# Tokens laid out for 32x32 block transposes, with evened first slots and float32 sums on GpSimd

**Trace summary.** How to read it: one execution, slowest core, us unless ns; L and a number is a source line. 1 busy time by engine, 2 the same in 40 slices (tenths; PEclk the granted TensorE clock), 3 DMA queues, 4 the chain that set the end, 5 groups by cost and what they waited for, 6 DMA issues and landing times.

```text
span 878.5 us, 16830 instructions; the slowest of 8 cores (873.8 to 878.5 us)
## 1 busy us (share of the span) xinstructions
PE 813.0 (93%) x5225; PEld 441.2 (50%) x5290; DVE 412.5 (47%) x724; ACT 607.7 (69%) x1286; POOL 137.1 (16%) x108
## 2 busy tenths in 40 slices
PE   3389989999999999999999999999999999998986
PEld 2244525464655546464554546464555546453554
DVE  3332425455454646445454645445454645343544
ACT  1277686778777777777777777777777777778501
POOL 1000021121203021121203012121203012121230
PEclk9779998999999999999999999999999999999998
DMA  9769140240414343140423333051333313011102
GB/s 174 139 135 199 33 118 16 25 155 2 121 60 73 109 73 109 27 142 13 111 71 73 109 67 115 15 135 34 85 97 73 109 25 109 1 57 41 65 33 96
DMA packets 44611, 71.24 MB, mean 81 GB/s; under 512 B 31856, under 2 KB 33264, under 8 KB 39920
## 3 DMA queue, kind: packets, MB, share of 16 engines
q1 hardware_dynamic: 42480, 62.97, 25.3%
q0 software_dynamic: 2048, 7.21, 5.2%
HBM read 49.33 MB, written 16.78 MB: 75 GB/s over the span
## 4 chain that ended last, share of the span: by engine, by line
PE 86%; DMA 5%; issue 3%; ACT 3%; DVE 2%; DVEq 0%; ACTq 0%; SPq 0%
PE ps_x L475 15%; PE ps_m L490 13%; PE ps_o L514 12%; PE ps_m L609 12%; PE ps_o L512 12%; PE ps_m L564 6%; PE ps_m L580 6%; DMA s_xtok<-xn 4%; PE ps_m L546 3%; ACT s_E L1173 3%; PE ps_m L526 2%; PE ps_m L614 2%; PE ps_m L529 1%; DMA s_x<-xt 1%; DMA y<-s_x 0%
## 5 line engine op out<-in xcount | busy, mean ns | idle before, releaser
L1173 ACT ACTIVATE s_E<-ps_x 128x1024 bf16<-128x1024 f32 x512 | 520.7, 1021 | 185.7 <-PE ps_x L477 185.3
L514 PE MATMUL ps_o<-s_E,s_vs 128*128 128x512 bf16 x512 | 194.2, 379 | 9.6 <-issue 4.6
L512 PE MATMUL ps_o<-s_E,s_vs 128*128 128x512 bf16 x465 | 177.6, 382 | 0.1
L609 PE MATMUL ps_m<-s_h,s_wwt 128*128 128x256 bf16 x960 | 121.5, 273 | 0.0
L490 PE MATMUL ps_m<-s_wv,s_h1T 128*128 128x512 bf16 x495 | 118.8, 383 | 2.7 <-issue 2.6
L475 PE MATMUL ps_x<-s_qn,s_ks 64*128 64x512 bf16 x256 | 97.3, 380 | 9.6 <-ACT s_E L1173 9.6
L440 POOL TENSOR_TENSOR s_xsq<-s_x 128x1024 bf16<-128x1024 f32 x16 | 30.3, 1893 | 481.0 <-DVE s_x L936 481.0
L475 PE MATMUL ps_x<-s_qn,s_kn 64*128 64x512 bf16 x256 | 99.7, 389 | 5.1 <-ACT s_E L1173 4.2
L609 PEld LDWEIGHTS ps_m<-s_h,s_wwt 128*128 128x128 bf16 x960 | 90.4, 98 | 25.7 <-issue 12.6
L1173 ACT ACTIVATION_READ_ACCUMULATOR s_E<-ps_x 128x1 f32 x512 | 102.4, 200 | 0.0
L512 PEld LDWEIGHTS ps_o<-s_E,s_vs 128*128 128x128 bf16 x512 | 49.7, 97 | 100.4 <-issue 58.2
(11 more groups left out here) (123 smaller groups left out, 830.9 us busy)
## 6 DMA issues: line engine op xcount, KB each, us to landing
s_xtok<-xn SPq DMA_DIRECT2D x32, 512.0 KB, 6.5
s_x<-xt SPq DMA_DIRECT2D x16, 1024.0 KB, 6.8
y<-s_x SPq DMA_DIRECT2D x15, 1024.0 KB, 3.9
s_ks<-s_kn SPq DMA_DIRECT2D x30, 128.0 KB, 3.4
s_wv<-wv POOLq DMA_DIRECT2D x1, 2048.0 KB, 34.3
s_wwt<-wwt POOLq DMA_DIRECT2D x1, 2048.0 KB, 21.1
s_wk<-wk POOLq DMA_DIRECT2D x1, 1024.0 KB, 14.5
s_wq<-wq POOLq DMA_DIRECT2D x1, 1024.0 KB, 20.9
```

Source lines behind the costliest of these rows:

```text
L512: e.matmul(ps_o[:, 0:512], w, et[:, 0:512], start=(i % 16 == 0), stop=(i % 16 == 15))
L514: e.matmul(ps_o[:, 512:1024], w, et[:, 512:1024], start=(i % 16 == 0), stop=(i % 16 == 15)).then_inc(p_o, 1)
L609: e.matmul(out[:, o * 256:(o + 1) * 256], wwt[:, w0:w0 + 128], h2[:, d * 256:(d + 1) * 256], start=(d == 0), stop=False)
L1173: e.activation(etile(g), ps_x[g % 2][:], AF.Exp, bias=0.0, scale=SCALE, accum_out=spart[b % 2][:, i:i + 1]).then_inc(a_e, 1)
```

**Old kernel.**

- Time, median of 3 runs: 879.21 us (878.29 to 882.67)
- The profiled execution's time: 880.6 us
- Its span on the slowest core: 878.5 us (cores: 873.8 to 878.5)
- Granted TensorE clock, all cores: 0.978 to 0.980
- TensorE (PE) busy: 813.0 us, 93% of the span
- ScalarE (ACT) busy: 607.7 us, 69%
- VectorE (DVE) busy: 412.5 us, 47%
- GpSimd (POOL) busy: 137.1 us, 16%
- Chain that ended last: PE 86%, DMA 5%, issue 3%, ACT 3%, DVE 2%

**Reference program.**

```python
def attn(x, Mq, Mk, Mv):                 # B sequences, H = 8, K = 64
    q = (x @ Mq).reshape(B, H, C, K)     # a reshape, no transpose:
    k = (x @ Mk).reshape(B, H, C, K)     # head h holds tokens 256h to 256h + 255
    v = (x @ Mv).reshape(B, H, C, -1)
    w = softmax(einsum('bhik,bhjk->bhij', q, k) / 8, axis=2)   # over the queries i
    return einsum('bhij,bhjv->bhiv', w, v).reshape(B, C, -1)

def ffn(x):                              # base product, and one of four low-rank experts
    gate = winner_of(softmax(l2norm(x @ Wp.T + bp) @ l2norm(sim) * exp(min(temp, CLAMP_MAX))))
    return x @ W.T + sum_e(gate[e] * (x @ Wd[e].T) @ Wu[e].T)

x = x + attn(layernorm(x), Mq, Mk, Mv)
x = x + ffn(layernorm(x))
```

**Patch.** The token input is stored by the host so that partition 32Q + a holds, of the tokens 32i + a of a block, the feature columns 128k + 32Q + j; one transfer of 1 MB with rows of 8 KB loads a block. Block 1 has a buffer of its own (the later residual buffer `x2[0]`). VectorE takes statistics of each quarter of a token, a product with `quart` averages the means and mean squares over the four quarters, and VectorE transposes the normalised block in 32x32 blocks; the DMA transposes and the TensorE transposes of blocks 0 and 1 go. In slots 0 and 1 the products of the next blocks are dealt out evenly between the score pairs, and VectorE instead of ScalarE evicts the queries there. In the second norm's sums GpSimd keeps squares in float32 and adds them itself, so that one 512-column float32 product gives both means; that product moves behind the first keys of the slot. The load of `wwt` waits for block 2's transposes.

Cut: buffers, semaphores, bank order, most removed lines, and the `first`/`count` pieces of `keys`, `queries` and `values` (a part of the same matmuls). `tokens(b)` is the buffer of block b; `h1g` the normalised block before its transpose.

```diff
+    w["quart"] = np.ascontiguousarray(np.tile(np.eye(32, dtype=np.float32), (4, 4)) / 4)
...
             xb = x[NB * c + ib]
-            m[f"xn{ib}"] = np.ascontiguousarray(xb)
+            m[f"xn{ib}"] = np.ascontiguousarray(
+                xb.reshape(8, 8, 32, 8, 4, 32).transpose(4, 2, 0, 1, 3, 5)
+                .reshape(128, 16384))
...
             def load_tokens(b):
                 if not is_block(b):
                     return
-                for tt in range(2):
-                    if b:
-                        e.wait_ge(d_h1, 2 * (b - 1) + tt + 1)
-                    r0 = (b % 8) * 256 + tt * 128
-                    e.dma_start(xtok[tt][:], dr[f"xn{b // 8}"].ap()[r0:r0 + 128, :]
-                                ).then_inc(x_tok[tt], 16)
+                if b >= 2:
+                    e.wait_ge(d_h1, 8 if b == 2 else 8 * b)
+                c0 = (b % 8) * 2048
+                e.dma_start(xg1[:] if b == 1 else xg[:],
+                            dr[f"xn{b // 8}"].ap()[:, c0:c0 + 2048]
+                            ).then_inc(x_in[b % 2], 16)
...
             load_tokens(0)
+            e.dma_start(quart[:], dr["quart"].ap()).then_inc(W["quart"], 16)
+            wait_parity(e, x_in, 0, 16)
+            load_tokens(1)
             e.dma_start(simx, dr["simx"].ap()).then_inc(W["simx"], 16)
             e.dma_start(tmpt[:, 0:1], dr["tempw"].ap()).then_inc(W["tempw"], 16)
-            load_tokens(1)
+            load_tokens(2)
+            e.dma_start(wpn[:], dr["wpn"].ap()).then_inc(W["wpn"], 16)
             e.dma_start(cst[:], dr["cst"].ap()).then_inc(W["cst"], 16)
             e.dma_start(bcol, dr["bcol"].ap()).then_inc(W["bcol"], 16)
             e.dma_start(brow32, dr["brow"].ap()).then_inc(W["brow"], 16)
-            load_tokens(2)
-            e.dma_start(wpn[:], dr["wpn"].ap()).then_inc(W["wpn"], 16)
             swap_k(0)
-            transpose_h1(2)
             load_tokens(3)
             for t in range(1, NBLK + 2):
...
             for b in range(NBLK):
                 xx = x2[b % 2]
-                n = 6 * b
+                n = 10 * b
                 e.wait_ge(d_xo, 4 * b + 2)
+                if b == 0:
+                    e.wait_ge(d_pp, 9)
+                else:
+                    e.wait_ge(g_ln, n)
+                e.tensor_tensor(xsq[:], xx[:, 0:1024], xx[:, 0:1024], op=ALU.mult
+                                ).then_inc(g_ln, 1)
+                e.tensor_tensor(pa[:], xx[:, 0:512], xx[:, 512:1024], op=ALU.add
+                                ).then_inc(g_ln, 1)
+                e.wait_ge(g_ln, n + 2)
+                e.tensor_tensor(pb[:], xsq[:, 0:512], xsq[:, 512:1024], op=ALU.add
+                                ).then_inc(g_ln, 1)
+                e.wait_ge(d_xo, 4 * b + 4)
+                e.wait_ge(g_ln, n + 3)
+                e.tensor_tensor(xsq[:], xx[:, 1024:2048], xx[:, 1024:2048], op=ALU.mult
+                                ).then_inc(g_ln, 1)
+                e.tensor_tensor(pa[:], pa[:], xx[:, 1024:1536], op=ALU.add
+                                ).then_inc(g_ln, 1)
+                e.wait_ge(g_ln, n + 4)
+                e.tensor_tensor(pb[:], pb[:], xsq[:, 0:512], op=ALU.add
+                                ).then_inc(g_ln, 1)
+                e.wait_ge(g_ln, n + 5)
+                e.tensor_tensor(pa[:], pa[:], xx[:, 1536:2048], op=ALU.add
+                                ).then_inc(g_ln, 1)
+                e.wait_ge(g_ln, n + 6)
+                e.tensor_tensor(pb[:], pb[:], xsq[:, 512:1024], op=ALU.add
+                                ).then_inc(g_ln, 1)
+                e.wait_ge(g_ln, n + 7)
                 if b:
...
+                    e.wait_ge(a_r2, b)
+                e.tensor_tensor(pc[:, 0:256], pa[:, 0:256], pa[:, 256:512], op=ALU.add
+                                ).then_inc(g_ln, 1)
+                e.wait_ge(g_ln, n + 8)
+                e.tensor_tensor(pc[:, 256:512], pb[:, 0:256], pb[:, 256:512], op=ALU.add
                                 ).then_inc(g_ln, 1)
...
             def statistics(t):
...
                 out = bank(t, "ST")
-                for d in range(DT):
-                    e.wait_ge(g_ln, 6 * b + (1 if d < 4 else 3))
-                    e.matmul(out[:, 256:512], onesb[:], xsq[:, d * 256:(d + 1) * 256],
-                             start=(d == 0), stop=(d == DT - 1))
-                e.wait_ge(g_ln, 6 * b + 6)
-                e.matmul(out[:, 0:256], ones32[:], pc[:], start=True, stop=True
+                e.wait_ge(g_ln, 10 * (b + 1))
+                e.matmul(out[:], ones32[:], pc[:], start=True, stop=True
                          ).then_inc(p_st, 1)
...
+            def first_means(t):
+                b = t + 2
+                if not is_block(b):
+                    return
+                e.wait_ge(d_ms, 2 * (b + 1))
+                if b == 0:
+                    e.wait_ge(W["quart"], 16)
+                free_bank(e, t, "N")
+                e.matmul(bank(t, "N")[:, 0:16], quart[:], mq.rearrange("p a b -> p (a b)"),
+                         start=True, stop=True).then_inc(p_n, 1)
...
+            def next_block(t, first, count):
+                for n in range(first, first + count):
+                    u, n8 = n // 8, n % 8
+                    if u < 2:
+                        keys(t, u, n8, 1)
+                    elif u < 4:
+                        queries(t, u - 2, n8, 1)
+                    else:
+                        values(t, u - 4, first=n8, count=1)
+            def first_blocks(first, count):
+                for n in range(first, first + count):
+                    if n < 32:
+                        next_block(0, n, 1)
+                    elif n < 64:
+                        values(0, (n - 32) // 8, 0, "U", n % 8, 1)
+                    else:
+                        next_block(0, n - 32, 1)
             def slot(t):
                 scores(t, 0)
+                keys(t, 0)
                 statistics(t)
-                keys(t, 0)
                 scores(t, 1)
                 output(t, 0, 2)
                 keys(t, 1)
...
                 output(t, 8, 2)
                 values(t, 1)
                 scores(t, 6)
+                first_means(t)
                 output(t, 10, 3)
                 project(t, 0)
                 scores(t, 7)
...
-            scores(0, 0)
...
-            prep_bias()
-            for t in range(1, NBLK):
+            for pair in range(16):
+                scores(0, pair)
+                if pair == 1:
+                    first_means(-1)
+                    prep_norm()
+                if 8 <= pair < 12:
+                    prep_logits(2 * pair - 16, 2)
+                if pair == 12:
+                    prep_bias()
+                if pair >= 2:
+                    first_blocks(7 * pair - 14, 7 if pair < 15 else 5)
+                if pair == 9:
+                    first_means(0)
+            t = 1
+            scores(t, 0)
+            next_block(t, 0, 8)
+            for pair in range(1, 9):
+                scores(t, pair)
+                output(t, 2 * pair - 2, 2)
+                next_block(t, 4 + 4 * pair, 4)
+            for pair in range(9, 15):
+                scores(t, pair)
+                next_block(t, 4 + 4 * pair, 4)
+                if pair == 10:
+                    first_means(t)
+                output(t, 2 * pair - 2, 2)
+            scores(t, 15)
+            output(t, 28, 4)
+            for t in range(2, NBLK):
                 slot(t)
...
             def first_stats(b):
...
+                if not is_block(b):
+                    return
+                wait_parity(e, x_in, b, 16)
+                for i in range(8):
+                    e.bn_stats(bnst[:, 6 * i:6 * i + 6],
+                               tokens(b)[:, i * 256:(i + 1) * 256]).then_inc(d_bs, 1)
+                for i in range(8):
+                    e.wait_ge(d_bs, 8 * b + i + 1)
+                    e.bn_aggr(mq[:, i, :], bnst[:, 6 * i:6 * i + 6]).then_inc(d_bn, 1)
+                e.wait_ge(d_bn, 8 * (b + 1))
+                e.tensor_tensor(msq[:], mq[:, :, 0], mq[:, :, 0], op=ALU.mult
+                                ).then_inc(d_ms, 1)
+                e.wait_ge(d_ms, 2 * b + 1)
+                e.tensor_tensor(mq[:, :, 1], mq[:, :, 1], msq[:], op=ALU.add
+                                ).then_inc(d_ms, 1)
+            def first_variance(t):
+                b = t + 2
+                if not is_block(b):
+                    return
+                e.wait_ge(p_n, b + 1)
+                e.tensor_copy(mv.rearrange("p a b -> p (a b)"), bank(t, "N")[:, 0:16]
+                              ).then_inc(done(t, "N"), 1)
+                read_out(e, t, "N")
+                e.tensor_tensor(msq[:], mv[:, :, 0], mv[:, :, 0], op=ALU.mult
+                                ).then_inc(d_fv, 1)
+                e.wait_ge(d_fv, 2 * b + 1)
+                e.tensor_tensor(mv[:, :, 1], mv[:, :, 1], msq[:], op=ALU.subtract
```

(210 more changed lines are left out.)

118 lines of the change are left out of this document (21 added, 97 removed).

**Estimate beforehand.** The prediction took TensorE to set the pace from slot 2 on and ScalarE alone to bound an evened slot 0; its terms summed as 879.2 - 9 - 3 + 3 = 870 us, range 860 to 880.

**Outcome.** New time over old: 1.0053, so slower.

The changed kernel takes 884.76 us (median of 7 runs), the kernel before 879.21 us: ratio 1.0053, 95% interval 1.0034 to 1.0071, so 0.5% slower.

A forecast was written before the change was run, and what follows sets the result against it.

The forecast's parts named there:

- slot 0: From block 1's keys, evenly dealt work leaves ScalarE alone as bound: 34 us instead of 42.1, slot 1 starting 9 us earlier.
- slot 1: Second slot, its work dealt evenly like the first: 3 us more gained, an estimate.
- the long slots: 14 slots from slot 2 on: TensorE sets the pace, products swapped count equal, VectorE has room; no change expected.
- the tail: Block-15 statistics wait for GpSimd, whose chain behind the last attention sum grows by three additions: 3 us lost.
- The early load: At the start, block 1's tokens, in one transfer asked some 3 us earlier, land near 20 us instead of 37.8.
- the longer chain: Block 0's longer chain, later query weights and four exponentials cost most of the load's gain; block 1's keys about 45 us.
- The rival that the prediction named: Tokens land late, start gains nothing, TensorE stalls half a microsecond in 14 slots: 886 us; slower by over 0.5% given 0.14.

**Why the prediction was wrong.**

The forecast was 870 us by four terms: slot 0 won 9 us, slot 1 won 3 us, the long slots nothing, the tail lost 3 us. The kernel became 5.5 us slower instead, at 884.8 us. In the profiled executions slot 1 began 1.9 us later, slot 1 gained 6.1 us, slot 2 lost 7.4 us, slots 3 to 14 gained 1.1 us and the tail lost 2.2 us.

- **The main cause of the slowdown: slot 2, which the prediction did not price.** It expected nothing over the 14 slots from slot 2 on. TensorE stood 7.9 us in slot 2 before the product that finishes block 0's sums, and the granted clock averaged 0.66 over the 15 us around it, a mean of the levels of 1.2 and 2.4 GHz. The evened slot 1 ends with its attention outputs, so GpSimd could begin the second half of the sums only at 131.4 us, when slot 2 had begun, and took 8.6 us. With that one product moved behind slot 2's queries the kernel took 874.9 us, 9.9 us less and 0.5% faster than before; 8.1 us of that are slot 2. Both halves of the cause were tried alone: with slot 1's old order there was no such wait (881.5 us), with the old, shorter sums it was 4.0 us (882.3 us). The prediction had worked out how much longer GpSimd's chain gets (some 3 us) but used it only for the tail, and asked of slot 1 only how long it gets, not what it leaves to cover the chain behind its last output. The Trainium skill, "TensorE: Matmul & The Clock Gate", section "HAM oscillation — how this bites in real kernels", says that a wait in TensorE's work, there for a DMA, brings its clock down. This trace agrees: within the 7.9 us of idleness the granted clock fell from 1.00 to 0.50, and the product behind it took 2.04 us, against 1.02 us where it was moved and ran at full clock.
- **Slot 0: the step that failed by most.** The prediction said that evenly dealt work leaves slot 0 bound by ScalarE alone, 34 us from block 1's keys to slot 1. It took 42.8 us (47.7 to 90.5 us), 8.8 more, and began 2.7 us later than forecast. What the prediction left out is TensorE's own work, which fills this stretch as much as ScalarE's does, and did so before the change. The stretch from 48 to 90 us in the kernel before (stretch, its length, busy us of TensorE, its weight loads, VectorE, ScalarE and GpSimd with their instructions, granted clock, DMA share, GB/s):

```profile
48.00:90.00 42.00, 38.21 (x219) 19.24 (x220) 13.41 (x26) 30.61 (x60) 1.96 (x3) 0.91 0.75 159
```

  In these 42 us TensorE was busy 38.2 us before and 38.3 us after, at a mean clock of 0.91 both times, and ScalarE 30.6 and 30.0 us: dealing the products out evenly moved neither. An estimate from the row after the change: 3.7 us idle, 9% of 42 us or 3.8 us lost to the lower clock, and 34.5 us of TensorE's work at full clock. That alone is as long as the 34 us forecast for ScalarE, so the forecast could only come true with no wait and no half clock. With the gate's norm product taken out of the way of block 1's keys and block 2's statistics taken earlier, slot 0 was 5.1 us shorter and the kernel took 881.2 us, so the waits in VectorE's order and the half clock behind them were a part of the loss. The wait for block 1's norm and the half clock behind that one stayed, and no run took them away.
- **The early load: right in its outcome.** Block 1's tokens landed at 23.9 us (forecast near 20, before 37.8); which of the reasons given (an earlier request, a buffer of its own, longer rows) did it, no run separates. It bought nothing: the longer chain (four exponentials, the first at 35.6 us, before the norm, then eight normalisations in 2.7 us and two transposes in 2.4 us) ended no sooner, as the prediction half allowed (45 us forecast, 47.7 measured, 46.6 before).
- **Slot 1: under-sized.** Forecast 3 us, measured 6.1 us; TensorE was busy 39.9 of 40 us. With the slot's old order put back into the changed kernel it took 44.6 us, so 4.2 us come from the evening itself. But this gain is what uncovered the sums in slot 2.
- **Long slots: right, by two terms that cancel.** Slots 3 to 14 went from 597.1 to 596.0 us. With the old sums they took 601.4 us: float32 sums save 0.45 us a slot, and the rest of the change costs 0.36 us a slot. VectorE had the room: 31.2 of 50 us.
- **Tail: right in size, by two terms that partly cancel.** 2.2 us lost against 3 forecast, with a wait of 2.8 us for GpSimd. With the old sums put back the tail was 4.7 us shorter (91.8 us, against 94.3 in the kernel before): the sums cost more than forecast, and the rest of the change gave some back.

The rival that the prediction named, 886 us, came near the time but by another way. Of it only this came true: the start gained nothing, and TensorE waited 2.1 us for block 0's keys, which VectorE evicted behind block 1's statistics. Tokens did not land late, and the slots from 3 to 14 did not stall; slot 2 alone did. No run joined the two edits that helped, the product moved in slot 2 and the waits taken out of slot 0.

**What to carry to other kernels.**

When a stage is packed tight, ask what its loose end had been hiding: find the chain that starts at the stage's last result, and who first needs its end. Here evening one slot gave 6.1 us and took 7.4 us in the next; moving the needy instruction some 10 us down its engine's list kept the gain. Work taken earlier in an engine's order also takes its waits along: with the gate's preparation put ahead of block 1's statistics, VectorE stood 18.3 us for a load of 0.5 KB that landed 28.7 us after its issue.

**What the hardware showed beside this.**

- VectorE and GpSimd slowed each other. In the changed kernel one scaling on VectorE (L877) took 1.96 us at 131.84 us, while GpSimd's square ran until 133.25 us; its mean over all 64 is 0.71 us. GpSimd's next addition took 1.71 us, against 1.25 us for those after it.

```profile
131.84 1.96 DVE L877 TENSOR_TENSOR s_vs<-s_vr,s_srec 128x512 bf16<-128x512 bf16 x1 [0.24 <-DVE s_srec L849]
```

  With the product moved behind slot 2's queries, VectorE worked on meanwhile, and the same seven GpSimd operations took 10.0 instead of 8.6 us:

```profile
131.84 1.89 POOL L451 TENSOR_TENSOR s_xsq<-s_x 128x1024 f32<-128x1024 f32 x1 [13.62 <-DVE s_x L1015]
133.69 1.71 POOL L453 TENSOR_TENSOR s_pa<-s_pa,s_x 128x512 f32<-128x512 f32 x1
135.37 1.71 POOL L456 TENSOR_TENSOR s_pb<-s_pb,s_xsq 128x512 f32<-128x512 f32 x1
...
141.07 0.72 POOL L470 TENSOR_TENSOR s_pc<-s_pb 128x256 f32<-128x256 f32 x1
```

  The Trainium skill, "SBUF — State Buffer", section "SBUF: two separate sides", says that the two share a pair of ports that one of them holds for a whole instruction. This trace agrees: the 1.4 us that the square still had to run and the 0.69 us that the scaling takes otherwise make 2.1 us, and it took 1.96.
- The transposes of a block cost VectorE 2.4 us (1.23 us for 128x1024 in bfloat16).
